# Four graph-attention layers on eight cores: TensorE's warm-up products in two parts, twelve at once and four behind the first load

### What does this kernel compute?

```python
def reference(x, adj, ...):              # x (64, 128, 256), adj (64, 128, 128), float32
    # layer 0: attention with 8 heads, biased by log(adj), then a norm
    q, k, v = x @ Wq.T + bq, x @ Wk.T + bk, x @ Wv.T + bv
    logits = einsum('bhqd,bhkd->bhqk', q, k) / sqrt(DK) + log(clip(adj, 1e-8))
    x = layer_norm(x + (softmax(logits) @ v) @ Wo.T + bo)
    # layer 1: masked attention of one head, from one number for each node
    x = masked_attention(x, adj, fc_w, fc_b, q_w, q_b, k_w, k_b) + x
    # layer 2: attention with 8 heads, biased by log(adj) and a gate; layer 3: masked attention again
    ...
    return x
```

### What does the change do?

The warm-up at the head of TensorE's program has twelve products in place of eight. Behind it four more of the same products wait for the first load (features of pair 0, query weights, constants). Then the queries of pair 0 follow as before.

```diff
         def pe_warm(pe, products):
 
             pe.wait_ge(warm_set, 1)
+            for _ in range(products):
+                nc.tensor.matmul(B[:, 3, :], warm[:, 0:P], warm[:, :], start=True, stop=True)
+
+        def pe_warm_on(pe, products):
+
+            wait_loaded(pe, "x0")
             for _ in range(products):
                 nc.tensor.matmul(B[:, 3, :], warm[:, 0:P], warm[:, :], start=True, stop=True)
...
-            pe_warm(pe, 8)
+            pe_warm(pe, 12)
+            pe_warm_on(pe, 4)
             pe_queries(pe, 0, 0)
             pe_keys(pe, 0, 1)
             pe_values(pe, 0, 2)
```

### Where does the old version spend its time?

How to read it: one execution, slowest core, us unless ns; L and a number is a source line. 1 busy time by engine, 2 the same in 40 slices (tenths; PEclk the granted TensorE clock), 3 DMA queues, 4 the chain that set the end, 5 groups by cost and what they waited for, 6 DMA issues and landing times. The chain is left out here.

```text
span 141.0 us, 4279 instructions; the slowest of 8 cores (137.9 to 141.0 us)
## 1 busy us (share of the span) xinstructions
PE 125.6 (89%) x1692; PEld 106.8 (76%) x1692; DVE 82.3 (58%) x173; ACT 89.7 (64%) x211; POOL 84.8 (60%) x100
## 2 busy tenths in 40 slices
PE   6379989999999999799996999699998999896882
PEld 2079979879878888699875997599887887774750
DVE  0052551617787395672389653975378367859873
ACT  3154339569059819777976785668636916698870
POOL 1023556998968894589660679558940994592200
PEclk9999999999999999999999999999999999999998
DMA  4999994000000000000000000000000000000134
GB/s 92 205 302 297 327 323 192 7 0 5 0 5 2 2 7 0 0 0 5 0 5 0 5 0 0 7 0 0 5 5 0 0 7 0 0 5 0 37 115 149
DMA packets 2275, 7.43 MB, mean 53 GB/s; under 512 B 208, under 2 KB 1232, under 8 KB 2000
## 3 DMA queue, kind: packets, MB, share of 16 engines
q1 hardware_dynamic: 2256, 7.17, 16.7%
HBM read 6.12 MB, written 1.05 MB: 51 GB/s over the span
## 5 line engine op out<-in xcount | busy, mean ns | idle before, releaser
L1377 POOL TENSOR_TENSOR E<-E,edge 128x512 f32<-128x512 f32 x32 | 40.5, 1283 | 13.8 <-ACT E L804 13.6
L1083 DVE TENSOR_REDUCE SC<-SC 128x16 f32<-128x2048 f32 x8 | 18.4, 2300 | 8.2 <-PE SC L368 8.2
L239 PE MATMUL B<-w_hi,XH 128*128 128x258 f32 (+1 forms) x64 | 19.3, 302 | 0.1
L240 PE MATMUL B<-w_lo,XH 128*128 128x258 f32 (+1 forms) x64 | 18.3, 285 | 0.0
L241 PE MATMUL B<-w_hi,XL 128*128 128x258 f32 (+1 forms) x64 | 18.1, 283 | 0.0
L1350 POOL TENSOR_TENSOR w_lo<-raw,w_hi 128x512 fp32r<-128x512 f32 x7 | 8.3, 1189 | 12.4 <-ACT w_hi L743 12.4
L255 PE MATMUL B<-XH,w_hi 128*128 128x256 f32 x64 | 12.1, 315 | 3.3 <-ACT w_hi L743 3.1
L239 PEld LDWEIGHTS B<-w_hi,XH 128*128 128x128 f32 x64 | 12.3, 192 | 1.4 <-issue 0.9
L255 PEld LDWEIGHTS B<-XH,w_hi 128*128 128x128 f32 x64 | 9.4, 206 | 5.0 <-ACT XH L752 4.0
L804 ACT ACTIVATE E<-SC,node 128x512 f32<-128x512 f32 x16 | 10.8, 693 | 3.0 <-PE SC L396 2.9
L240 PEld LDWEIGHTS B<-w_lo,XH 128*128 128x128 f32 x64 | 12.3, 192 | 0.0
(11 more groups left out here) (119 smaller groups left out, 309.0 us busy)
## 6 DMA issues: line engine op xcount, KB each, us to landing
raw<-in_raw SPq DMA_DIRECT2D x2, 1024.0 KB, 17.0
raw<-in_raw SPq DMA_DIRECT2D x2, 512.0 KB, 13.9
raw<-in_raw SPq DMA_DIRECT2D x1, 896.0 KB, 11.7
raw<-in_raw SPq DMA_DIRECT2D x1, 768.0 KB, 16.4
out<-raw SPq DMA_DIRECT2D x3, 256.0 KB, 2.2
raw<-in_raw SPq DMA_DIRECT2D x1, 640.0 KB, 8.7
raw<-in_raw SPq DMA_DIRECT2D x1, 597.5 KB, 5.8
out<-raw SPq DMA_DIRECT2D x2, 128.0 KB, 1.8
```

Of the source, the lines that this page charges most:

```text
L239: nc.tensor.matmul(o, l_hi, r_hi, start=start, stop=False)
L240: nc.tensor.matmul(o, l_hi, r_lo, start=False, stop=False)
L1083: nc.vector.tensor_reduce(SC[:, 0, 0:R4 * JM].rearrange("p (r c) -> p r c", c=JM), SC[:, :, :].rearrange("p r (c n) -> p r c n", c=JM), AX ...
L1377: nc.gpsimd.tensor_tensor(e, e, edge[:, f, g, :].unsqueeze(1).broadcast_to([P, 2 * KT, N]), ALU.mult)\
```

### How long did it take before?

| What | us |
|---|---|
| Time, median of 3 runs | 142.67 (142.31 to 142.96) |
| Time of the profiled execution | 142.74 |
| Its span on the slowest core, core 0 | 141.0 |
| Spans of cores 0 to 7 | 141.0, 137.9, 139.4, 138.9, 138.6, 140.4, 140.4, 138.5 |
| TensorE busy on core 0 | 125.6 (89%) |
| ScalarE busy on core 0 | 89.7 (64%) |
| GpSimd busy on core 0 | 84.8 (60%) |
| VectorE busy on core 0 | 82.3 (58%) |

### What happened to the run time?

Run time went down by 0.73%.

The changed kernel takes 141.66 us in the median of 7 executions, against 142.44 us of the kernel before beside it. The ratio is 0.9927, with a 95% interval of 0.9897 to 0.9956, about 1.04 us less. The prediction had 140.6 us and a range of 139.7 to 142.1: the direction and the range held, but half of the gain forecast (2.1 us) came.

What follows compares the result with a forecast made beforehand. The prediction took TensorE's clock to bound the opening. The slowest core's span was to fall from 141.0 to 138.9 us, 2.1 us, which taken off 142.67 us gave 140.6 us, between 139.7 and 142.1.

Steps and rivals of the forecast that it cites:

- the loss of the opening: TensorE's first pair: first scores 3.54 us apart on two cores, spans 3.1 us apart, so what the opening loses stays lost.
- the clock would be up when the last four products start: Warm-up behind the load on core 0: the last four take 0.9 us at the high clock, to 7.5 us.
- the way to a slower kernel: Clock not up for the last four: 1.8 us, first product at 8.4 us on late cores; 143.2 us; slower 0.05.
- free of gaps: Core 0's warm-up: twelve products run to about 6.4 us, load lands at about 6.57 us, TensorE nearly without a gap.
- They cost a late core nothing: Core 0's last four warm-up products end at 7.5 us, before the weights' high part at 7.86 us, so cost nothing.
- the base: Span of the slowest core before the change, from which the gain is counted: 141.0 us.
- the slowest core after: Whole span after the change: one of the middle cores becomes slowest, at 138.9 us.
- The mechanism: End of the first projections: value weights' low part at 10.95 us, its products about 1.6 us, scores near 12.5 us.
- the time falls as the longest span does: Whole kernel: the 2.1 us off the slowest core's span comes off the time in full, 142.67 to 140.6 us.
- the end of the sixteen products: Warm-up on early cores: on core 1 it ends near 6.7 us, 0.7 us after 5.97, partly absorbed by later waits.

### Why the direction and the range held, and half of the gain was missing

**The main cause of the gain: the slowest cores no longer run their opening at the low clock.** In the kernel before, the slowest core in time was one whose first load landed late. On it the queries and keys of the first pair ran at the low level of TensorE's clock (1.2 GHz): four products of 256 columns in 1.20 us, against 0.73 us on a core at 2.4 GHz, and the first scores started at 14.90 us. After the change a core with an equally late load (6.68 against 6.57 us) started them at 13.13 us, and its span was 139.3 in place of 141.0 us. Over executions the longest span fell from 140.7 to 139.2 us. Sixteen products at once gave the same (139.1 us, ratio 0.9934 beside 0.9927), and no warm-up products at all gave the time of eight (ratio 1.0007), so what counts here is that TensorE works on until the late load is near.

**That the loss of the opening stays to the end: right.** The prediction read this from two cores. From the first scores to the end of the span the late core took 126.1 us before and 126.2 us after.

**That the clock would be up when the last four products start: right on the late cores.** They took 1.04 and 1.24 us there, not 1.8, and the way to a slower kernel didn't come about. TensorE wasn't quite as free of gaps as said (0.29 us before the last four on one of these cores, 1.07 on the other), and kept the clock. They cost a late core nothing, as forecast: from the load to the first real product it is 1.28 us, against 1.29 before. On the core that came to set the time in the profiled execution, one with an early load, they took 1.48 us. Both parts are needed for reliability, or one longer part in their place. With twelve products alone the longest span was 139.95 us, and with eight and four behind the load 140.0 us, because in each the clock could fall again in the queries of a late core: in the two profiled executions it did on the slowest core, which had been 1.58 and 1.73 us without work. The mean granted clock of 0.988 or less that such a fall leaves stands on the core of the longest span in 9 of 10 and in 7 of 12 executions, and on no core with sixteen products, in two parts or in one. Twelve alone still gave a ratio of 0.9942, and eight and four 0.9956, more than half of the gain each.

**First step that missed: the base.** The prediction took 141.0 us for the slowest core before, from one execution. Twelve more gave 140.7 us in the median. That is 0.3 us of the missing 1.1.

**Second step: the slowest core after.** It was put at 138.9 us, a core of the middle in the one profile of before (which had another at 139.4), with the late cores' scores at 12.5 us. They started at 13.07 to 13.13 us on two cores, as the loads of the key and value weights landed later than on the core reckoned with, and the low part of the value weights was ready at 11.46 us, not at 10.95. The longest span was 139.2 us: another 0.3 us. The mechanism, that the projections end 1.6 us behind that low part, was right (11.51 to 13.13 us).

**Third and largest step: that the time falls as the longest span does.** The prediction took the whole difference of spans off the time. The time less the longest span was 1.79 us before and 2.35 us after, so 0.56 us came back.

In the profiled execution after, the slowest core by time was no late one. It was core 5, whose load landed early (4.67 us) and whose span was 139.1 us, not the longest (139.3). The warm-up products held it until 7.40 us, where such a core had begun at 5.97 before, though scores at 11.96 us were only 0.6 us later than the best before. The prediction had put the end of the sixteen products at 6.7 us on early cores, though its own terms (twelve to 6.4 us, four more in 0.9) give 7.3; it was 7.75 us on core 5. With the late cores faster and the early ones held, the two cores of a pair can come to their stores at nearly the same time. Cores 4 and 5 did, 0.29 us apart, and the wait for the last store was 2.4 us on core 5 in place of 1.4; in the three other pairs of that execution the stores stayed 1.1 us and more apart. With twenty-four products, where nearly all cores begin together, it was 2.4 us too, and the kernel was no faster than before (ratio 1.002) though the clock was up everywhere.

That the wait is longer when neighbouring cores store together is read from the traces; no run moved the stores alone. It lies inside the span, so it can't be the 0.56 us, and the cause of these stays open. What the runs show is this. The time less the longest span was 1.74 to 1.86 us in each of 97 executions of kernels with fewer warm-up products (eight, none, twelve alone, eight and four). In the three kernels with sixteen or more it was 1.8 to 2.8 us, with medians of 2.31 to 2.43. It isn't that the longest span is short there: one execution with twelve products had a longest span of 138.8 us, shorter than the 139.2 us of the changed kernel, and a difference of 1.82 us. Nor is it only that early cores have more time outside their spans: with sixteen products at once the slowest core was one with a late load (7.26 us), and it had 2.75 us outside.

The three steps add up, by spans: 0.3 + 0.3 + 0.56 = 1.16 us, and 2.1 - 1.16 = 0.94 us. The medians of the executions with spans, 142.53 us before and 141.59 us after, differ by 0.94 us, and the ratio gives 1.04 us. So the range held in spite of three sizes that each erred to the hopeful side; its upper end of 142.1 us left room for them.

### What carries over to other kernels?

Warm TensorE until the slowest core's first input is about to land, not for a fixed small number of products: eight products that end 2 to 3 us before the first real one of the late cores were worth nothing here, sixteen gave 0.7%, and twenty-four gave it all back. On several cores, take the load times and the clock in the opening from every core's timeline and the longest span from several executions, as one profile may show a core that is later than most. When the slowest core is made faster, ask which core is the slowest then, and whether cores that used to end apart now store together.

### What did the runs show of the hardware that was not expected?

- In a pair of neighbouring cores one gets its first load early and the other late. In the profiled execution after, that work began at 4.63 and 6.68 us on cores 0 and 1, at 4.84 and 6.74 on 2 and 3, at 6.17 and 4.67 on 4 and 5, and at 5.69 and 4.95 on 6 and 7; before, it was 6.57 and 4.69 on cores 0 and 1. Which of the two is late changes from execution to execution. The Trainium skill, HBM Reference, section "Specifications (TRN2)", says that the two cores of a pair share the bandwidth of one memory domain. The loads and the slower stores of pairs that end together agree with this; no run here had a core alone.
- The clock rises at a different point of the same products on each core: twelve products from 1.18 us on took from 4.31 to 5.30 us on the eight cores of one execution, and with eight products and four behind the load it was up on one core after 1.73 us without work (the four took 1.04 us), while on two others of that execution it wasn't after 1.09 and 1.31 us (1.89 us). The Trainium skill, TensorE: Matmul & The Clock Gate, section "What's actually happening", says that the number of slow products varies from run to run; the trace agrees, and shows it from core to core too.
- The clock can fall while TensorE is busy again: on the slowest core with twelve products it was up at 8.02 us and at the low level from about 9.6 us on, with 1.58 us without work before 8.02 and none after. The granted clock is 1.00 from 6.3 to 9.6 us and 0.50 from 9.7 to 13.0.
- The granted clock shows such a fall, but not a clock that hasn't risen yet: core 0 before has a mean of 0.996 though its first 24 real products ran at the low level, and a stretch of it from 8 to 12 us reads 1.00. The starts of products of one shape tell it: there they are 0.213 us apart (256 columns), against 0.12 us once the clock is up.
